# Order of the casts and of the matrix pieces in the filter stage of a float32 kernel on one core

**Profiler page.** One profiled execution on the slowest core, in us unless ns is written; L12 is line 12 of the kernel. 1 busy time (PEld: TensorE's weight loads), 2 busy tenths in 40 slices (PEclk: granted clock), 3 DMA queues, 4 the chain that ended last, 5 costly groups with the idle time before them and its releaser, 6 DMA issues.

```text
span 1351.5 us, 22396 instructions
## 1 busy us (share of the span) xinstructions
PE 1209.6 (90%) x6284; PEld 1059.0 (78%) x6285; DVE 983.0 (73%) x612; ACT 291.3 (22%) x288; POOL 345.9 (26%) x167
## 2 busy tenths in 40 slices
PE   0399998899999996988999989999997996999886
PEld 0299997899999995867888868788886875878775
DVE  8665358733575336999979999885779949959970
ACT  1233332233332320111112111212111121121111
POOL 5233332233333331211222122222211121121220
PEclk9999999999999997998999989999998998999988
DMA  7157786698977747866766676675856657666421
GB/s 189 65 161 236 240 248 210 204 272 272 282 218 229 247 148 186 203 163 163 179 157 171 168 171 171 169 175 137 193 127 152 164 132 169 153 160 152 112 71 42
DMA packets 154823, 238.59 MB, mean 177 GB/s; under 512 B 14098, under 2 KB 112530, under 8 KB 154770
## 3 DMA queue, kind: packets, MB, share of 16 engines
q1 hardware_dynamic: 90866, 134.60, 39.0%
q10 hardware_dynamic: 63904, 103.31, 26.2%
HBM read 170.46 MB, written 70.03 MB: 178 GB/s over the span
## 4 chain that ended last, share of the span: by engine, by line
issue 78%; POOL 13%; DVE 4%; PE 3%; DVEq 1%; POOLq 1%; ACT 0%
POOL t_split L367 6%; POOL u_split L374 6%; PE prod_ps L1035 3%; DVE wt L807 2%; DVE wt L803 1%; DVEq L886 0%; DVE turned L798 0%; POOL big L356 0%; DVEq L867 0%; DVE raw L796 0%; POOL big L355 0%; POOL big L360 0%; POOL big L359 0%; POOLq L363 0%; POOLq L376 0%
## 5 line engine op out<-in xcount | busy, mean ns | idle before, releaser
L1035 PE MATMUL prod_ps<-wt,u_split 128*128 x3312 | 770.3, 395 | 59.1 <-DVE wt L807 42.1
L1035 PEld LDWEIGHTS prod_ps<-wt,u_split 128*128 128x128 f32 x3312 | 632.0, 191 | 197.1 <-issue 65.2
L976 PE MATMUL prod_ps<-t_split,u_split 128*128 128x400 f32 (+7 forms) x2304 | 380.2, 322 | 28.2 <-ACT u_split L433 14.4
L976 PEld LDWEIGHTS prod_ps<-t_split,u_split 128*128 128x128 f32 x2304 | 366.5, 191 | 38.8 <-issue 26.2
L374 POOL TENSOR_TENSOR u_split<-plain,u_split 128x1024 fp32r<-128x1024 f32 x69 | 169.5, 2456 | 651.4 <-ACT u_split L484 651.4
L798 DVE STREAM_TRANSPOSE turned<-raw 128x2048 f32<-128x2048 f32 x64 | 262.8, 4106 | 2.2
L807 DVE TENSOR_TENSOR wt<-turned,wt 128x2048 f32 (+1 forms) x64 | 245.3, 3833 | 9.6 <-DVE wt L803 9.2
L367 POOL TENSOR_TENSOR t_split<-strip,t_split 128x1024 fp32r<-128x1024 f32 x64 | 155.4, 2429 | 309.9 <-ACT t_split L427 309.9
L860 DVE STREAM_TRANSPOSE plain<-xn 128x1024 f32<-128x1024 f32 x69 | 146.4, 2121 | 93.1 <-POOL u_split L374 79.0
L772 DVE TENSOR_TENSOR u_split<-turned_ps,u_split 128x1024 fp32r<-128x1024 f32 x64 | 78.2, 1221 | 147.6 <-ACT u_split L433 147.6
L491 ACT COPY res<-prod_ps 128x1024 f32<-128x1024 f32 x69 | 70.2, 1017 | 482.6 <-issue 304.4
(11 more groups left out here) (157 smaller groups left out, 122.1 us busy)
## 6 DMA issues: line engine op xcount, KB each, us to landing
raw<-in_L_cond_weight_dram SPq DMA_DIRECT2D x256, 256.0 KB, 4.7
xn<-x_dram ACTq DMA_DIRECT2D x138, 256.0 KB, 2.8
out_dram<-res ACTq DMA_DIRECT2D x138, 256.0 KB
x_in<-in_x_dram SPq DMA_DIRECT2D x64, 512.0 KB, 4.4
strip<-kpad_dram SPq DMA_DIRECT2D x64, 512.0 KB, 4.7
x_dram<-x_in ACTq DMA_DIRECT2D x64, 512.0 KB, 4.3
kpad_dram<-kmat SPq DMA_DIRECT2D x4, 64.0 KB, 5.6
c_sb<-in_L_cond_C_dram SPq DMA_DIRECT2D x1, 32.0 KB, 2.2
```

The source lines that it names most:

```text
L976: ins = T.matmul(acc[:, lo:hi], u[:, lhs, m, :], t[:, rhs, lo - P * m:hi - P * m], start=(m == 0 and (lhs, rhs) == (0, 0)), stop=(P * m + ...
L1035: ins = T.matmul(prod_ps[:, s, HALF * half:HALF * half + HALF], u_split[s][:, lhs, c, :], wt[:, bass.ds(at_buf + at_w, HALF)], start=(c == ...
```

**Starting point.**

| | before |
|---|---|
| median of 3 runs | 1349.63 us (1349.14 to 1353.03) |
| profiled execution, time / span | 1353.25 / 1351.5 us |
| filter stage on TensorE, first to last product | 62.8 to 510.6 us |
| TensorE / VectorE / ScalarE / GpSimd busy over the span | 90% / 73% / 22% / 26% |
| granted clock of TensorE, mean | 0.972 |
| one head with nothing else on VectorE, transposes to transposes (271.49 to 278.04 us) | 6.55 us |
| in it, TensorE from the start of a head's products to the end of the next head's transposes | about 3.0 us |
| VectorE, copied result / low part of the rows, mean | 1.21 / 1.22 us |
| VectorE, a piece's diagonal step, seen at 210.43 us | 0.46 us |
| VectorE, a piece's cast, mean in the filter stage | 1.22 us |

**Computes.**

```python
# per head h: y = irfft(rfft(x, 2L) * rfft(K[h], 2L))[..., :L] + x * D[h]
x = x + y * (arange(L)[None, :] < length[:, None])[:, None, :]     # "x1"
w = weight[adapter_ids]                                             # (128, 1024, 1024)
x = x + einsum('bsi,boi->bso', x, w)
```

**Change tried.** ScalarE makes the high part of the next head's rows before it waits for the copied result and stores x1, where it did so after the store. VectorE makes a piece's cast and subtraction ahead of the low part of the next head's rows, where it did so after it. The first matrix's pieces are at heads 18, 21, 24 and 27, where they were at 18, 20, 22 and 24.

```diff
-        FIRST_MATRIX_AT = (18, 20, 22, 24)
+        FIRST_MATRIX_AT = (18, 21, 24, 27)
...
                     if h + 1 < H:
                         filter_high(h + 1)
+                    if h + 1 < H:
+                        rows_high(h + 1)
                     if h >= 1:
                         store_x1(h - 1)
-                    if h + 1 < H:
-                        rows_high(h + 1)
...
                     if h in pieces:
                         pieces[h][0]()
+                    if h - 1 in pieces and h - 1 != SECOND_MATRIX_AT[-1]:
+                        for part in pieces[h - 1][1:]:
+                            part()
                     if h + 1 < H:
                         rows_low(h + 1)
                     if h in meanwhile:
                         meanwhile[h]()
-                    if h - 1 in pieces and h - 1 != SECOND_MATRIX_AT[-1]:
-                        for part in pieces[h - 1][1:]:
-                            part()
```

**Forecast.** TensorE was taken to set the filter stage's pace wherever VectorE has no piece; half of the early window's 4.1 us and nearly all of the pieces' 18.9 gave about 21 us off: 1329 us, between 1324 and 1340.

**Effect.** Faster: a run takes 1.7% less time than it did.

| | before | after |
|---|---|---|
| median of 4 runs | 1349.39 us (1347.82 to 1353.03) | 1327.35 us (1324.25 to 1330.15) |
| ratio, 95% interval | | 0.9829 (0.9805 to 0.9853) |
| span of the profiled execution | 1351.5 us | 1328.5 us |
| filter stage, first to last product on TensorE | 62.8 to 510.6, 447.8 us | 62.1 to 488.0, 425.9 us |
| the rest, last product of the filter stage to the end | 840.9 us | 840.5 us |

The account below looks back on a forecast made before the run.

Parts of the forecast that it names:

- The path: Filter stage, around pieces: TensorE idles 2.02 us because ScalarE's cast waits behind the store of the late copied result.
- The price of the subtraction: VectorE's subtraction in a piece's second head, filter stage: taken as 4.49 us.
- The work of a piece: VectorE, filter stage: 0.46 + 4.09 us at a piece's first head, 1.22 + 4.49 us at its second.
- Pieces two heads apart would not fit: VectorE, filter stage: such pieces would need 15.1 us of work in 13.1 us.
- The size: Filter stage: 23 us at most to regain, about 21 us expected.
- sum of idle time and lower clock: Three filter-stage windows: TensorE idle 17.1 us together, granted clock of 0.96 to 0.98 taking 5.9 us, 23 us at most.
- the early window: Filter-stage stretch where long filter steps hold VectorE: perhaps half of its 4.1 us comes back.
- The later stores: Stores of x1 go out some 3 us later in a plain head, which six row buffers should hide.
- The strongest way to slower: Later stores delay row and strip loads on the one queue, each of 60 heads waits 0.2 us: 1355 us; slower 0.02.

**Why the forecast gain came, and where its reasons were wrong.**

**What set the time.** The main cause of the 22 us was a collision of VectorE's subtraction for a matrix piece with GpSimd's subtraction for the filter. In the kernel before, VectorE's started 0.01 to 0.03 us behind GpSimd's at all six pieces of the filter stage and took 4.48 to 4.50 us for 2.29. The copied result behind it came late, ScalarE's store waited for that result and the cast for the store, and TensorE stood for 2.02 us. With the change it takes 2.29 us at all six pieces. The proof: in the kernel before with GpSimd held back by a copy of 0.21 us on ScalarE and the pieces of the first matrix three heads apart, but both old orders, the filter stage fell from 447.8 to 426.6 us (whole change: 425.9) and the kernel from 1349.74 to 1330.75 us. With GpSimd held back and nothing else changed, the kernel fell from 1348.23 to 1337.61 us; of its waits at the pieces it kept 4.7 us, all for the low part between pieces two heads apart. With only the spacing changed, the two pieces of the first matrix whose subtraction took 4.50 us stalled TensorE for 2.0 us each and the two at 2.29 us did not.

A second collision, of a piece's diagonal step (2.68 us where it takes 0.47 clear of GpSimd), did not set the time: in the kernel after it took 2.67 to 2.68 us at six of seven pieces, and TensorE's waits there come to 0.56 us.

The Trainium skill, page "SBUF — State Buffer", section "Who interferes with whom", says that a VectorE instruction with two SBUF inputs contends with a GpSimd instruction that reads SBUF, and that the order of issue decides which of the two is blocked. The traces of the subtraction agree: VectorE's lost 2.2 us when GpSimd's of 2.37 us was 0.02 us ahead, and with GpSimd second it was GpSimd's that grew, to 3.05 us when it began 1.48 us behind and to 4.43 us when it began 0.10 us behind. Within 0.03 us the starts in a trace do not tell who waits: in the kernel before, three diagonal steps began 0.02 to 0.03 us ahead of GpSimd's and took 2.67 to 2.68 us all the same, and one that began 0.03 us ahead, at 420.98 us, took 0.47 us while GpSimd's took 2.69.

**The path: read rightly, but not to its source.** The forecast said that TensorE waits for a cast that stands behind the store of a late copied result. That chain is in the trace before, where six casts released by the late copied result end six waits of TensorE. But the queue passes on a delay and does not make one: with GpSimd later and pieces three apart, the cast stood behind the store as before and no piece stalled. With ScalarE's order alone the filter stage took 426.4 us, but there the subtraction also took 2.29 us, as the low part and with it the piece came earlier, so that run does not show what freeing the cast is worth by itself.

**The price of the subtraction: wrong.** The forecast took 4.49 us from one line of the trace as what the instruction costs. It costs 2.29 us; the other 2.2 us were a wait inside it, which no column of idle time shows. The clue was in the trace before: the instruction started 0.02 us behind GpSimd's, and in the second stage of the same trace it took 2.25 to 2.29 us 18 times, and 4.06 to 4.46 us 40 times, each of these 0.09 to 0.48 us behind a subtraction of GpSimd, as here (time line, before):

```profile
534.27 2.29 DVE L807 TENSOR_TENSOR wt<-turned,wt 128x2048 f32 x1
...
544.46 2.40 POOL L374 TENSOR_TENSOR u_split<-plain,u_split 128x1024 fp32r<-128x1024 f32 x1 [12.87 <-ACT u_split L484]
544.55 4.45 DVE L807 TENSOR_TENSOR wt<-turned,wt 128x2048 f32 x1 [0.16 <-DVE wt L803]
```

**The work of a piece: right by luck.** The forecast put a piece at 0.46 + 4.09 us at its first head and 1.22 + 4.49 us at its second, 10.3 us, and found that it fits three heads by about a us. The first piece of the kernel after took 2.67 + 4.25 and 1.21 + 2.29 us, 10.4 us. The subtraction was put 2.2 us too high and the diagonal step 2.2 us too low, as both are long only where they meet GpSimd's, and the two errors cancelled. The low part was ready at 201.07 us and TensorE took it up at 202.05, so the us to spare was there.

**"Pieces two heads apart would not fit": wrong.** The forecast had 15.1 us of work in 13.1 us, with 4.49 us for the subtraction in it. With both orders changed and the pieces left two heads apart, TensorE was idle for 0.00 of 95 us and the filter stage took 424.3 us against 425.9 with the whole change. The spacing alone let two of four pieces miss GpSimd's subtraction; on top of the orders no gain of it is seen in the stage. Of the three parts, ScalarE's order alone gives 21.4 us of the stage (18.6 us by the medians), VectorE's alone 18.7 (14.3), the spacing alone 7.7 (2.9), all three 21.9 (22.0). So they do not add up: each takes the subtraction out of GpSimd's way at all or some of the pieces.

**The size: nearly right, with one term too small.** The sum of idle time and lower clock, 23 us at most and about 21 expected, met 22.0 us by the medians and 21.9 in the stage. It holds whatever made the waits, as it counts them and not their cause. Half of the 4.1 us of the early window was expected back and all of it came: from 75 to 120 us TensorE is busy for 45.00 of 45.00 us at clock 1.00. There VectorE's steps of the filters collide as well. A subtraction of 128x1536 elements took 3.82 us before and takes 1.76 us after, where it starts ahead of GpSimd's, as the cast of the rows and with it VectorE's work comes earlier. Before, then after:

```profile
85.84 3.18 POOL L367 TENSOR_TENSOR t_split<-strip,t_split 128x1024 fp32r<-128x1024 f32 x1 [2.84 <-ACT t_split L427]
86.82 3.82 DVE L656 TENSOR_TENSOR big<-big,big 128x1536 f32<-128x1536 f32 x1
```

```profile
85.01 1.76 DVE L656 TENSOR_TENSOR big<-big,big 128x1536 f32<-128x1536 f32 x1
85.55 3.46 POOL L367 TENSOR_TENSOR t_split<-strip,t_split 128x1024 fp32r<-128x1024 f32 x1 [3.15 <-ACT t_split L427]
```

The runs that kept ScalarE's order kept a wait of 2.0 to 2.3 us there.

**The later stores: hardly any harm, as forecast.** The strongest way to slower was that stores sent later delay the loads behind them. The loads did slow down: the stores of x1 landed after 6.1 us in the median where they had after 4.3, the strips after 5.9 where they had after 4.7, and ScalarE's waits for strips rose from 2.2 to 28.1 us. Little of that reached TensorE. Its only wait in the pieces' stretch, 0.56 us for the low part, does begin with a late strip: GpSimd's subtraction came late with it and met the cast of a piece, which took 2.90 us for 1.21 (time line, after).

```profile
254.08 1.05 ACT L427 CAST t_split<-strip 128x1024 fp32r<-128x1024 f32 x1 [4.57 <-DMA strip<-kpad_dram]
...
255.21 2.38 POOL L367 TENSOR_TENSOR t_split<-strip,t_split 128x1024 fp32r<-128x1024 f32 x1 [6.12 <-ACT t_split L427]
255.77 2.90 DVE L803 CAST wt<-turned 128x2048 fp32r<-128x2048 f32 x1
...
262.18 5.88 PE L976 MATMUL prod_ps<-t_split,u_split 128*128 128x512 f32 x36 [0.56 <-DVE u_split L772]
```

That this strip was late because of the stores is not shown.

**What is left.** The 40 long subtractions of the trace before lie in the second stage, whose code is the same in both kernels, and TensorE waits there for a piece's subtraction for 42.1 us before and 40.8 us after. No run moved GpSimd's work there, so what the collision costs in that stage is open.

**What to carry to other kernels.**

Before a long instruction's time from a trace goes into a sum, look at every time that instruction has in the trace: two clusters of durations for one shape (here 2.29 and 4.49 us), with another engine's instruction starting just before each long one, point to a wait hidden in the busy time. Then ask for the start times and not only for the loads: here a shift of GpSimd by a copy of 0.21 us took 10.6 us off the kernel. And where several parts of a change each break the same chain, measure each alone, since their gains need not add up, and some, like the spacing here, may turn out to bring nothing on top of the others.

**What the runs showed of the hardware that was not expected.**

- A kernel got 10.6 us faster because an instruction of 0.21 us was added on ScalarE, which moved GpSimd's start from 0.01 to 0.03 us ahead of VectorE's subtraction to behind it at all six pieces.
- A cast of 128x2048 elements on VectorE, with one input, took 2.90 and 3.17 us in the kernel after where GpSimd's subtraction had begun 0.56 and 0.28 us ahead of it, and 1.21 to 1.23 us at the other pieces.
- Granted clock: in the kernel before, TensorE stood for 2.02 us four times, 16.4 us apart, with a further wait of 0.89 us behind each of the first three. After the third wait 12 matmuls took 2.03 us at 245.11, at a granted clock of 1.00 (the 2.4 GHz level); after the fourth they took 3.31 us at 261.51, and the stretch from 261.51 to 264.90 us was granted 0.55, near the 1.2 GHz level. With the waits gone the windows of the filter stage shown above are granted 1.00.
